# Attention scores in four row groups, from four copies of queries and keys

### What does this kernel compute?

```python
AD, SC = 16, 32
attn_part, non_attn_part = (xg[:, :SC], xg[:, SC:])
qkv = _conv1x1(attn_part, qkv_w, qkv_b)
q = qkv[:, :AD].reshape(B, AD, H * W)
k = qkv[:, AD:2 * AD].reshape(B, AD, H * W)
v = qkv[:, 2 * AD:].reshape(B, SC, H * W)
scale = AD ** (-0.5)
attn = jax.nn.softmax(jnp.einsum('bcn,bcm->bnm', q, k) * scale, axis=-1)
out = jnp.einsum('bcm,bnm->bcn', v, attn).reshape(B, SC, H, W)
attn_out = _conv1x1(out, proj_w, proj_b)
y = jnp.concatenate([attn_out, non_attn_part], axis=1)
h = jax.nn.relu(_conv1x1(y, ffn1_w, ffn1_b))
return _conv1x1(h, ffn2_w, ffn2_b)
```

### What was edited?

Queries and keys are made in four copies, at partitions 0, 32, 64 and 96. The product that makes them is issued twice, once for queries (slot 0) and once for keys (slot 1), each into its own half of `pA`; values move to slot 5. The four matmuls of a score block use four row groups. Turned scores are made for two units at once, in every second slot, after all earlier exponentials. The row of maxima is copied to four places in place of two.

```diff
-        wqk = sb("wqk", [SC, 4 * SC])
+        wqk = sb("wqk", [SC, 8 * SC])
...
-        qq, kk = sb("qq", [2 * SC, HW]), sb("kk", [2 * SC, HW])
+        qq, kk = sb("qq", [4 * SC, HW]), sb("kk", [4 * SC, HW])
...
-                    for r in (AD, SC + AD):
+                    for r in range(AD, 4 * SC, SC):
                         sync.dma_start(qq[r:r + 1, :].rearrange("a (t p) -> a t p", p=P), nmaxT[:, :]).then_inc(nmax_in, 16)
...
-                if s == 2:
+                if s == 6:
                     v.wait_ge(v_done, b + 1)
...
                     for w in range(2):
-                        rows, t = slice(w * SC, w * SC + AD), 2 * p + w
+                        g, t = 2 * j + w, 2 * p + w
+                        rows = slice(g * SC, g * SC + AD)
                         mm = pe.matmul(pA[:, w * HW + j * HALF:w * HW + (j + 1) * HALF], qq[rows, t * P:(t + 1) * P],
                                        kk[rows, j * HALF:(j + 1) * HALF], start=True, stop=True)
...
             def turned_scores(b, u):
-                j, p = u // 4, u % 4
+                j = u // 4
                 if u == 0:
-                    pe.wait_ge(nmax_in, 32 * (b + 1))
-                if u >= 2:
-                    pe.wait_ge(exp_done, UNITS * b + u - 1)
-                for w in range(2):
-                    rows, t = slice(w * SC, w * SC + AD + 1), 2 * p + w
-                    mm = pe.matmul(pA[:, (u % 2) * HW + w * HALF:(u % 2) * HW + (w + 1) * HALF], kk[rows, t * P:(t + 1) * P],
-                                   qq[rows, j * HALF:(j + 1) * HALF], start=True, stop=True)
-                mm.then_inc(st_done, 1)
+                    pe.wait_ge(nmax_in, 64 * (b + 1))
+                else:
+                    pe.wait_ge(exp_done, UNITS * b + u)
+                for x in range(2):
+                    for w in range(2):
+                        g, t = 2 * x + w, 2 * ((u + x) % 4) + w
+                        rows = slice(g * SC, g * SC + AD + 1)
+                        mm = pe.matmul(pA[:, x * HW + w * HALF:x * HW + (w + 1) * HALF], kk[rows, t * P:(t + 1) * P],
+                                       qq[rows, j * HALF:(j + 1) * HALF], start=True, stop=True)
+                    mm.then_inc(st_done, 1)
...
-                if s == 0:
+                if s in (0, 1):
...
-                        mm = pe.matmul(pA[:, j * HALF:(j + 1) * HALF], wqk[:, :], Y[b % 3][0:SC, 0, j * HALF:(j + 1) * HALF], start=True, stop=True)
+                        mm = pe.matmul(pA[:, s * HW + j * HALF:s * HW + (j + 1) * HALF], wqk[:, s * P:(s + 1) * P], Y[b % 3][0:SC, 0, j * HALF:(j + 1) * HALF], start=True, stop=True)
                     mm.then_inc(qk_done, 1)
-                if s == 1:
+                if s == 5:
                     pe.wait_ge(ex_done, b + 1)
...
-                if 13 <= s < 13 + UNITS:
+                if s in range(13, 13 + UNITS, 2):
                     turned_scores(b, s - 13)
...
-                if s == 0:
-                    act.wait_ge(qk_done, b + 1)
-                    act.activation(qq[:, :], pA[0:2 * SC, 0:HW], ACT.Identity, bias=bqk[0:2 * SC, 0:1]).then_inc(qk_in, 1)
-                    act.activation(kk[:, :], pA[2 * SC:4 * SC, 0:HW], ACT.Identity, bias=bqk[2 * SC:4 * SC, 0:1]).then_inc(qk_in, 1)
+                if s in (0, 1):
+                    act.wait_ge(qk_done, 2 * b + s + 1)
+                    act.activation((qq, kk)[s][:, :], pA[:, s * HW:(s + 1) * HW], ACT.Identity, bias=bqk[:, s:s + 1]).then_inc(qk_in, 1)
```

More of the change, by code:

```diff
@@ L116, in phase_conv @@
         fc1_b, fc2_b = sb("fc1_b", [64, 1]), sb("fc2_b", [P, CH])
-        bqk, bv = sb("bqk", [4 * SC, 1]), sb("bv", [P, SC])
+        bqk, bv = sb("bqk", [4 * SC, 2]), sb("bv", [P, SC])
         ffn1_b, ffn2_b = sb("ffn1_b", [P, HID_T]), sb("ffn2_b", [P, CH])
@@ L2393 @@
         fc2=np.asarray(L0_conv_fc2_w).T, fc2_b=vector_tiles(L0_conv_fc2_b),
-        wqk=np.concatenate([twice(qkv[:AD].T), twice(qkv[AD:2 * AD].T)], 1), wv=qkv[2 * AD:].T,
-        bqk=np.concatenate([twice(qkv_b[None, :AD]), twice(np.append(qkv_b[AD:2 * AD], np.float32(1))[None])], 1).T, bv=on_all(qkv_b[2 * AD:]),
+        wqk=np.concatenate([twice(qkv[:AD].T)] * 2 + [twice(qkv[AD:2 * AD].T)] * 2, 1), wv=qkv[2 * AD:].T,
+        bqk=np.concatenate([twice(qkv_b[None, :AD])] * 2 + [twice(np.append(qkv_b[AD:2 * AD], np.float32(1))[None])] * 2, 1).reshape(2, P).T, bv=on_all(qkv_b[2 * AD:]),
         comb=np.concatenate([joined, joined]),
```

### What did one profiled run look like?

How to read it: one execution, slowest core, us unless ns; L and a number is a source line. 1 busy time by engine, 2 the same in 40 slices (tenths; PEclk the granted TensorE clock), 3 DMA queues, 4 the chain that set the end, 5 groups by cost and what they waited for, 6 DMA issues and landing times. The chain is left out here.

```text
span 5745.7 us, 60543 instructions
## 1 busy us (share of the span) xinstructions
PE 5223.8 (91%) x20839; PEld 2390.1 (42%) x20839; DVE 3931.1 (68%) x7261; ACT 2130.1 (37%) x3395; POOL 1299.7 (23%) x1066
## 2 busy tenths in 40 slices
PE   5999999999613599999999999599999999999999
PEld 2333333333202444444444444245555555444444
DVE  3666666666489689999999999326666666044566
ACT  2323232332100076666666666133333333232111
POOL 0000000000000001111111111178888880710000
PEclk9999999999855799999999999799999999999999
DMA  4242433310200024433333433211121121216765
GB/s 185 81 172 92 172 117 129 128 41 26 50 0 4 26 89 117 117 118 111 113 113 115 118 114 108 91 48 51 54 58 50 54 60 44 65 47 211 230 223 186
DMA packets 361456, 564.34 MB, mean 98 GB/s; under 512 B 112176, under 2 KB 186644, under 8 KB 360504
## 3 DMA queue, kind: packets, MB, share of 16 engines
q1 hardware_dynamic: 248880, 290.35, 17.0%
q0 software_dynamic: 77696, 200.59, 10.2%
q10 hardware_dynamic: 34568, 69.49, 3.3%
HBM read 312.54 MB, written 247.66 MB: 97 GB/s over the span
## 5 line engine op out<-in xcount | busy, mean ns | idle before, releaser
L2182 PE MATMUL tail_k_h<-tail_X,tail_w 128*128 128x512 f32 x2048 | 914.9, 599 | 19.7 <-DMA tail_T<-t2F 12.4
L1851 POOL DMA_INDIRECT tail_G<-table,tail_src_i x512 | 833.2, 1627 | 186.4 <-issue 154.2
L2293 ACT ACTIVATE tail_H<-tail_k_h,tail_b 128x512 f32<-128x512 f32 x512 | 348.8, 687 | 886.4 <-PE tail_k_h L2182 886.0
L2193 PE MATMUL tail_k_o<-tail_H,tail_w 128*128 128x512 f32 x1472 | 646.7, 592 | 0.0
L1912 DVE TENSOR_TENSOR tail_hot<-tail_lanes,tail_digits 128x16384 bf16<-128x16384 bf16 x48 | 417.2, 8692 | 256.0 <-PE tail_k_counts L2170 234.2
L2182 PEld LDWEIGHTS tail_k_h<-tail_X,tail_w 128*128 128x128 f32 x2048 | 386.0, 192 | 495.7 <-issue 466.3
L404 PE MATMUL conv_pH<-conv_Y,conv_ffn 128*128 128x512 f32 x1024 | 495.9, 616 | 4.4 <-DVE conv_Y L322 2.2
L2193 PEld LDWEIGHTS tail_k_o<-tail_H,tail_w 128*128 128x128 f32 x1472 | 279.7, 190 | 352.1 <-issue 352.1
L550 ACT ACTIVATE conv_H<-conv_pH,conv_ffn_b 128x512 f32<-128x512 f32 x256 | 175.9, 687 | 470.9 <-PE conv_pH L404 470.5
L2284 ACT ACTIVATE tail_YS<-tail_k_o,tail_b_c 128x512 f32<-128x512 f32 x184 | 126.5, 688 | 505.2 <-PE tail_k_o L2193 505.2
L404 PEld LDWEIGHTS conv_pH<-conv_Y,conv_ffn 128*128 128x128 f32 x1024 | 181.1, 191 | 293.5 <-issue 280.7
(11 more groups left out here) (390 smaller groups left out, 8754.9 us busy)
## 6 DMA issues: line engine op xcount, KB each, us to landing
running<-conv_nothing POOLq DMA_DIRECT2D x32, 3072.0 KB, 22.1
ssm_CB<-cumT SPq DMA_DIRECT2D x128, 512.0 KB, 4.9
early<-tail_YS ACTq DMA_DIRECT2D x92, 512.0 KB
tail_YE<-early SPq DMA_DIRECT2D x23, 2048.0 KB, 16.8
ssm_EB<-ecumT SPq DMA_DIRECT2D x224, 128.0 KB, 3.9
tail_ge<-gates SPq DMA_DIRECT2D x23, 1024.0 KB, 8.9
conv_X<-x POOLq DMA_DIRECT2D x16, 1024.0 KB
t<-conv_X SPq DMA_DIRECT2D x16, 1024.0 KB, 4.0
```

What stands on the lines that cost most here:

```text
L1851: pool.indirect_dma_start(G[u][:, c, :], None, D["table"], bass.IndirectOffsetOnAxis(ap=src_i[u][:, c:c + 1], axis=0), bounds_check=M - 1, ...
L2182: mm = pe.matmul(k_h[m % 3][:, :], w1[:, x, k, f * P:(f + 1) * P], X[j % 2][:, k, :], start=(k == 0), stop=(k == CH - 1))
L2193: mm = pe.matmul(k_o[o][:, :], w2[:, x, f, o * P:(o + 1) * P], H[x % 2][:, f, :], start=(f == 0), stop=(f == FT - 1))
L2293: act.activation(H[x % 2][:, f, :], k_h[m % 3][:, :], ACT.Gelu, bias=b1[:, x, f:f + 1]).then_inc(M_["gelu_in"], 1)
```

### What were the times without the change?

| | |
|---|---|
| time before, median of 3 | 5753.74 us (5750.18 to 5761.0) |
| profiled execution, its own time | 5747.47 us |
| its span | 5745.7 us |
| PE busy | 5223.8 us (91%) |
| DVE busy | 3931.1 us (68%) |
| ACT busy | 2130.1 us (37%) |
| exponentials, line 537, one of 128 | 1024 ns |
| maxima, line 314, all 128 | 150.8 us |
| both score products, lines 428 and 440, from 200 to 1700 us | 111.2 and 126.9 us |

### What was predicted before the run?

TensorE was taken to bound attention (busy 1331.71 of 1340 us). Per image, scores save 3.2 us and turned scores 4.0, the added product costs 1.91: net 5.3, 80 us over 15 images, giving 5674 us, range 5655 to 5706.

### What happened to the run time?

Run time went down by 1.7%.

The changed kernel takes 5661.29 us (median of 4 runs, 5651.15 to 5663.11), the kernel before 5754.85 us in the same comparison: ratio 0.9832, 95% interval 0.982 to 0.9844, 93.6 us less. The profiled execution took 5663.11 us, its span 5661.3 us.

A forecast was written before the change was run, and what follows sets the result against it.

The forecast's parts named there:

- A block of four matmuls takes about 1.1 us in four groups: Attention on TensorE: a score block falls from 1.91 to about 1.1 us, two turned units from 2 x 1.05 to 1.1.
- The way to a slower time: no more than two row groups overlap: Attention on TensorE: score blocks stay at 1.91 us, 16 images lose 17 us, 5771 us; slower by over 0.2% given 0.05.
- The added product costs 1.91 us an image: Attention on TensorE: the second query/key product adds another block of 1.91 us to each image.
- Net 5.3 us an image for fifteen images, 80 us: Attention phase: savings less the added product give 5.3 us an image; 15 of 16 images run in TensorE's full queue.
- The four row copies in place of two have some 5 us to land: Before turned blocks: the four small copies of the row of maxima have some 5 us to land; new waits look small.
- The first image counts as nothing: Start of attention: the first image has no feed-forward work beside it, and its gain was counted as nothing.
- The waits for maxima, exponentials and values stay small: Attention on TensorE: maxima (2.36 us) behind 3.7 us of feed-forward, two exponentials (1.02 each) behind about 5.6; values before first use.

### Why was the prediction right?

The forecast was 5674 us with a range from 5655 to 5706; 5661.29 us lies in it. The main cause is shown: matmuls in four row groups run side by side on TensorE, the engine that is hardly ever free in the attention phase. A block of eight passes took 1.07 us in four groups and 1.91 us in two. With score blocks alone put back into two groups the kernel took 5700.51 us, with turned blocks alone put back into two groups 5724.82 us, with turned units also made one at a time again 5740.86 us, and with both kinds of scores as before but the four copies kept 5783.9 us, slower than the kernel before (5749.87 us beside these runs). That the total came within 13 us of the forecast is in part luck: the first image, counted as nothing, gave 22.5 us, while the full queue gave 7 us less than forecast and a later phase took some 10 us longer. Without the first image's part the time would have been about 5684 us, still in the range.

Point by point:

- *A block of four matmuls takes about 1.1 us in four groups.* It takes 1.07 us. By this, scores save 4 x 0.84 = 3.4 us an image (3.2 forecast) and turned scores 8 x 1.05 - 4 x 1.07 = 4.1 us (4.0 forecast). The Trainium skill, TensorEngine Tiling (Array Packing), under Tiling Modes, says that 32-row tiles make four independent tiles of the array that run in parallel; the trace agrees, with 1.07 us where eight passes over the full array took 3.63 us from start to start.
- *The way to a slower time: no more than two row groups overlap.* It did not come about: then a block of four would have stayed at 1.91 us, and it took 1.07. (Its price was put at 17 us; 1.91 less 0.8 us over 16 images is 18.)
- *The added product costs 1.91 us an image.* It does: the product stands twice in an image, 1.9 us each from start to start (703.70 to 705.61 and 707.53 to 709.43 us), and with nothing but the copies and slots the kernel was 34 us slower than before, 25.9 us of that in the attention phase.
- *Net 5.3 us an image for fifteen images, 80 us.* In the middle of the phase an image takes 84.24 us, 5.45 less than before. Over all fifteen it is 73.2 us, where 15 x 5.45 would be 81.8. Two losses that were not in the sum make up the difference, the next two points.
- *The four row copies in place of two have some 5 us to land.* This step failed. In five of the fifteen images TensorE stood still for them. Below are TensorE's own waits for the copy from 200 to 1400 us, before and after (total, times, longest): 8.2 us after, 2.1 us before.

```profile
PE conv_pA L440 <- DMA conv_qq<-conv_nmaxT: 2.1, 1, 2.1
```

```profile
PE conv_pA L443 <- DMA conv_qq<-conv_nmaxT: 8.2, 5, 2.8
```

The time to land did not shrink: from the start of the transpose of the maxima to the turned block it is 5.4 us in both kernels (783.97 to 789.33 us before, 732.16 to 737.51 after). But SyncE's queue issues four copies in 2.7 us where it issued two in 1.3, and it issues them while a burst still runs: the clearing of memory for a later phase, which fills all 16 DMA engines. In five images the burst ended too late for them. First SyncE's queue in the changed kernel for two images, the second of them with a wait (line 207 stores an image, line 198 copies the row), then the ends of the two bursts (columns: PE, PEld, DVE, ACT, POOL busy us, granted clock, DMA share, GB/s):

```profile
702.87 0.37 SPq L207 DMA_DIRECT2D t<-conv_X  x1
732.77 2.68 SPq L198 DMA_DIRECT2D conv_qq<-conv_nmaxT  x4
...
787.11 0.37 SPq L207 DMA_DIRECT2D t<-conv_X  x1
817.01 4.27 SPq L198 DMA_DIRECT2D conv_qq<-conv_nmaxT  x4
875.26 0.37 SPq L207 DMA_DIRECT2D t<-conv_X  x1
```

```profile
734.00:736.00 2.00, 2.00 (x6) 0.94 (x5) 1.81 (x3) 0.00 (x0) 0.00 (x0) 1.00 0.66 266
736.00:738.00 2.00, 2.00 (x8) 0.69 (x10) 1.93 (x4) 0.00 (x0) 0.00 (x0) 1.00 0.05 10
...
820.00:822.00 2.00, 1.82 (x5) 0.51 (x3) 1.93 (x4) 0.00 (x0) 0.00 (x0) 1.00 1.03 418
822.00:824.00 2.00, 0.00 (x0) 0.00 (x0) 1.97 (x4) 0.00 (x0) 0.00 (x0) 1.00 0.32 123
```

The first burst ends at about 735 us, ahead of the turned block at 737.51. The second ends between 822 and 823 us, and the turned block starts at 824.01, 2.20 us late. The five images with a wait are the five in which the copies took 3.8 us or more to issue; in the ten others it was 2.7 to 2.9. Where score blocks use four groups, the copies are issued 29.9 us after the store of an image, and where they use two, 33.3 us after it, nearer to the end of the burst. In the three kernels with 29.9 us TensorE waited in five images, 8.2 to 9.5 us in all; in the two with 33.3 us once, 0.4 us, and not at all. So these rows put the lateness down to how much of the burst is still to come when the copies are issued; a kernel without the clearing was not tried.

- *TensorE's clock was not in the sum.* Behind the first image TensorE stands mostly idle, waiting for VectorE and ScalarE (busy 3.03 us from 88 to 96 us in the changed kernel), the granted clock goes to 0.50 (1.2 GHz), and the first blocks of the full queue run at half rate. In the changed kernel five blocks of 3.7 us lie there and a sixth that is half slow (96.38 to 116.52; 1.91 us each at the full rate and 1.07 the sixth, about 9.5 us lost), in the kernel before three and the start of a fourth (118.94 to 132.16, about 5.6 us lost), 3.9 us of difference. The windows of the changed kernel (columns as above):

```profile
96.00:100.00 4.00, 3.62 (x4) 1.17 (x4) 3.21 (x9) 2.37 (x2) 0.00 (x0) 0.50 0.00 0
100.00:106.00 6.00, 6.00 (x8) 2.34 (x8) 0.00 (x0) 1.80 (x2) 0.00 (x0) 0.50 0.00 0
106.00:112.00 6.00, 6.00 (x7) 1.67 (x6) 0.00 (x0) 1.39 (x2) 0.00 (x0) 0.50 0.00 0
112.00:118.00 6.00, 6.00 (x16) 1.96 (x15) 1.34 (x2) 1.09 (x2) 0.00 (x0) 0.66 0.00 0
118.00:125.00 7.00, 7.00 (x34) 3.52 (x32) 4.58 (x5) 2.06 (x3) 0.00 (x0) 1.00 0.01 2
```

From the store of one image to the next, the five images with a wait are 1.4, 1.4, 0.6, 2.8 and 3.9 us longer than 84.24 us, 10.1 us in all; in the kernel before one image is 5.4 us longer than 89.69 us. These figures hold the waits and the slow passes behind some of them. Both losses together are (10.1 - 5.4) + 3.9 = 8.6 us, and 81.8 less 73.2 are 8.6 us.

- *The first image counts as nothing.* This term was the one most in error: the first image gave 22.5 us, by the start of the first feed-forward product (118.9 us before, 96.4 after). Without feed-forward work TensorE waits on the other engines, and a turned unit took 5.1 us from start to start before: half-rate passes, one exponential, the weighted product, in turn. Added one after another, the copies and slots cost 2.7 us there (118.9 to 121.6), score blocks in four groups gave 5.2 (to 116.4), two turned units in one go 13.1 (to 103.3) and their four groups 6.9 (to 96.4). Parts of these are passes that reach the full rate earlier, at about 75 us in the changed kernel against 106 us before. TensorE's timeline of the kernel before and of the changed one:

```profile
74.94 2.08 PE L440 MATMUL conv_pA<-conv_qq,conv_kk 17*128 17x512 f32 x4
78.14 1.98 PE L452 MATMUL conv_pP<-conv_PR,conv_vT 128*64 128x512 f32 x4 [1.12 <-ACT conv_PR L537]
80.05 2.08 PE L440 MATMUL conv_pA<-conv_qq,conv_kk 17*128 17x512 f32 x4
```

```profile
67.74 2.09 PE L443 MATMUL conv_pA<-conv_qq,conv_kk 17*128 17x512 f32 x8 [10.22 <-DMA conv_qq<-conv_nmaxT]
70.94 3.68 PE L455 MATMUL conv_pP<-conv_PR,conv_vT 128*64 128x512 f32 x8 [1.11 <-ACT conv_PR L539]
74.55 1.38 PE L443 MATMUL conv_pA<-conv_qq,conv_kk 17*128 17x512 f32 x8
...
78.98 1.14 PE L443 MATMUL conv_pA<-conv_qq,conv_kk 17*128 17x512 f32 x8
```

- *The waits for maxima, exponentials and values stay small.* They do: from 200 to 1400 us the copies of the row are the only thing for which TensorE's turned blocks stand still, and no score block waits at all. Between two turned blocks stand 5.85 us of other work (738.58 to 744.43 us), where about 5.6 were forecast.

In the two profiled executions the attention phase ends 95.7 us earlier and the whole program 84.4 us; the state-space phase, from its first product to the first one of the tail, took 10.5 us longer in the changed one (1759.0 against 1748.5 us). In the four experiments it was longer than before by 7 to 12 us too, the one with nothing but copies and slots among them. Why, stays open: nothing was run for it, and there is one profile of the kernel before.

### What carries over to other kernels?

Where TensorE sets the pace and the contraction is 16 or 17 deep, four copies of the operands in four row groups are worth a second product to make them: here 1.91 us spent for 7.5 us saved in each image. Do not leave the one iteration that runs alone at the ends of a pipeline out of the sum: there the order of hand-overs counts, and it gave 22.5 of the 95.7 us that the attention phase gained. Small transfers that were in time can be late in a shorter queue, even where they have as long to land as before (5.4 us here), because they come to lie further inside a burst of large ones; so look at when the large ones run.

### What did the runs show of the hardware?

In the first image passes ran at half their later rate while the profile's granted clock read 1.00 (from 28 to 68 us in the kernel before and after, and on from there): a score block in two groups took 3.78 us there and 1.99 later, a turned unit of four passes 2.08 us and 1.13 later. This ended at about 75 us with pairs in four groups, at about 90 us with pairs in two, and at about 104 us with units one by one and score blocks in four groups. What ends it no run shows: with pairs in two groups TensorE was busy without a gap from 68 to 92 us, and still at half the rate until about 90.

A slowing that the granted clock does show stands in the midst of the phase. In the changed kernel, behind a gap of 2.20 us in which TensorE waited for the copied rows, the clock read 0.57 from 826 to 830 us, and four passes took 2.88 us in place of 1.98. The length of the gap does not settle it: behind 2.75 us in another image of the same kernel the clock stayed at 1.00, and with pairs in two groups it fell to 0.63 and then 0.52 behind a gap of 1.42 us (318 to 326 us). TensorE's timeline of the changed kernel at both gaps:

```profile
653.28 1.14 PE L443 MATMUL conv_pA<-conv_qq,conv_kk 17*128 17x512 f32 x8 [2.75 <-DMA conv_qq<-conv_nmaxT]
654.35 1.98 PE L415 MATMUL conv_pH<-conv_H,conv_ffn 128*128 128x512 f32 x4
...
824.01 1.14 PE L443 MATMUL conv_pA<-conv_qq,conv_kk 17*128 17x512 f32 x8 [2.20 <-DMA conv_qq<-conv_nmaxT]
825.09 2.88 PE L415 MATMUL conv_pH<-conv_H,conv_ffn 128*128 128x512 f32 x4
827.90 1.83 PE L455 MATMUL conv_pP<-conv_PR,conv_vT 128*64 128x512 f32 x4
```
